# A three-stage kernel whose last stage finds its places, shares, first rows and constants on the chip, runs the first attention without mixed weights in between, and mixes weights behind its first products

**Profile.** The page is one execution under the profiler, slowest core; times in us unless marked ns, Lnnn a source line. Parts: engine busy times, 40 slices in busy tenths (PEclk is TensorE's granted clock), DMA queues, the critical chain, the costliest instruction groups (busy, mean ns, idle before and its releaser), DMA issues. The chain is left out here.

```text
span 1510.5 us, 18612 instructions
## 1 busy us (share of the span) xinstructions
PE 1269.6 (84%) x6433; PEld 698.4 (46%) x6434; DVE 982.7 (65%) x1328; ACT 584.0 (39%) x945; POOL 570.5 (38%) x370
## 2 busy tenths in 40 slices
PE   7786877788667747979998567999999999999998
PEld 3444534545444423435777333444445444544443
DVE  6898999999999957695665456645453435333222
ACT  4556855846766722434444233421121012101000
POOL 0766975985897605626664202000200020000000
PEclk8885985796557967989999878999999999999999
DMA  6001103103010046457654424211400030000000
GB/s 241 4 15 56 56 15 112 56 1 113 1 56 28 0 156 231 131 163 240 192 174 146 178 84 153 70 57 43 125 0 1 0 126 1 0 1 28 1 0 28
DMA packets 47008, 116.53 MB, mean 77 GB/s; under 512 B 6964, under 2 KB 8244, under 8 KB 45656
## 3 DMA queue, kind: packets, MB, share of 16 engines
q1 hardware_dynamic: 38952, 88.57, 16.7%
q0 software_dynamic: 7984, 27.01, 6.3%
HBM read 84.20 MB, written 31.36 MB: 77 GB/s over the span
## 5 line engine op out<-in xcount | busy, mean ns | idle before, releaser
L296 POOL TENSOR_TENSOR s_drive<-s_du,s_b_all 128x1024 f32<-128x1024 f32 x128 | 303.1, 2384 | 135.9 <-DVE s_state L566 97.5
L566 DVE TENSOR_TENSOR_SCAN s_state<-scan_decay,s_drive 128x1024 f32<-128x1024 f32 x128 | 290.6, 2275 | 5.0 <-POOL s_drive L296 2.8
L699 PE MATMUL scan_turned<-s_ident,s_state 128*128 128x128 f32 x1024 | 190.8, 340 | 85.0 <-DVE s_acc L578 66.0
L699 PEld LDWEIGHTS scan_turned<-s_ident,s_state 128*128 128x128 f32 x1024 | 151.3, 176 | 161.7 <-DVE s_state L566 108.8
L436 ACT ACTIVATE scan_decay<-s_delta,s_a_neg 128x511 f32<-128x511 f32 x256 | 165.9, 682 | 135.1 <-DVE s_state L566 134.5
L1958 DVE SCALAR_TENSOR_TENSOR f_hid<-ffn_u,f_sg 128x512 f32<-128x512 f32 x64 | 44.2, 691 | 226.6 <-PE ffn_u L2083 226.6
L2083 PE MATMUL ffn_g<-f_xt,f_wg 128*128 128x512 f16 x768 | 179.4, 384 | 12.4 <-DVE f_hid L1958 11.0
L2092 PE MATMUL ffn_out<-f_wo,f_h 128*128 128x512 f16 x768 | 175.6, 379 | 1.4 <-DVE f_wo L1888 1.4
L2083 PE MATMUL ffn_u<-f_xt,f_wl 128*128 128x512 f16 x768 | 176.2, 379 | 0.0
L578 DVE SCALAR_TENSOR_TENSOR s_acc<-scan_turned,s_c_col,s_acc 128x512 f32<-128x512 f32 x224 | 156.5, 733 | 21.7 <-PE scan_turned L699 19.7
L1838 ACT ACTIVATE f_sg<-ffn_g 128x512 f32<-128x512 f32 x64 | 38.2, 597 | 320.2 <-PE ffn_g L2083 320.2
(11 more groups left out here) (229 smaller groups left out, 1679.3 us busy)
## 6 DMA issues: line engine op xcount, KB each, us to landing
expert_out_scratch<-m_xs SPq DMA_DIRECT2D x39, 256.0 KB, 2.1
s_b_all<-b_rows_scratch SPq DMA_DIRECT2D x4, 2048.0 KB, 7.2
s_b_all<-b_rows_scratch SPq DMA_DIRECT2D x4, 1536.0 KB, 8.0
m_raw_up<-w_up SPq DMA_DIRECT2D x10, 512.0 KB, 5.2
m_raw_dn<-w_down SPq DMA_DIRECT2D x10, 512.0 KB, 6.7
s_xs<-x SPq DMA_DIRECT2D x4, 1024.0 KB, 5.6
x_scratch<-s_xs SPq DMA_DIRECT2D x4, 1024.0 KB, 4.3
m_xs<-x_scratch SPq DMA_DIRECT2D x4, 1024.0 KB, 12.7
```

The source lines that it names most:

```text
L296: nc.gpsimd.tensor_tensor(drive[:, k % RING], du[:, b % 2, 2 * j:2 * j + 2, :], b_all[:, n, :].unsqueeze(1).broadcast_to([P, 2, L]), ALU.m ...
L566: nc.vector.tensor_tensor_scan(dst, by, add, 0.0, ALU.mult, ALU.add).then_inc(scan_done, 1)
L699: mm = nc.tensor.transpose(dst[:, e * P:(e + 1) * P], src(e), ident[:])
```

**Starting point.**

| what | value |
|---|---|
| time, median of 3 runs | 1503.19 us (1502.09 to 1511.15) |
| profiled execution: time / span | 1512.36 us / 1510.5 us |
| granted TensorE clock, mean of the span | 0.881 |
| PE / DVE / ACT / POOL busy, whole span | 84% / 65% / 39% / 38% |
| last stage: first DMA issue | 847.09 us |
| last stage: first up product of row 0 | 919.87 us |
| last stage: row 0's tiles, up to its first final addition | 919.87 to 1077.44 us |

**Computes.**

```python
x = x + tanh(g_xattn[0]) * ssm(ctx_1024, layernorm(x), ...)          # stage 1: selective scan
x = x + tanh(g_ffn[0]) * moe(layernorm(x), ...)                      # stage 2: 8 experts, top 2, one shared
# stage 3: attention, then a gated feed-forward with a Walsh-Hadamard transform
q = ctx_1024 @ Wq.T + bq;  k = ctx_1024 @ Wk.T + bk                  # (4, 512, 128)
att = softmax(q @ k.T)                                               # (4, 512, 512)
x = x + tanh(g_xattn[1]) * (layernorm(x) contracted with att)
h = fwht(silu(layernorm(x) @ W1.T) * (layernorm(x) @ W3.T))          # 2048 wide
x = x + tanh(g_ffn[1]) * (h @ W2.T)                                  # x: (4, 512, 512)
```

**Modification.** Places, shares and the rows of batch row 0 stay in SBUF from the expert stage on, in a structure `Kept`; their stores and loads fall away. Context of row 0, weights of query and key, biases, identity, Hadamard matrix and gates are loaded during the expert stage, into room shared with the expert stage's raw weights. The first attention uses six more PSUM banks, runs its product in one piece, takes the exponential from PSUM and normalises on ScalarE; statistics are taken row tile by row tile. Of the 16 mixed weight tiles, four follow the first attention product and twelve stand among the first four tiles of row 0 (after an up or a down product); the steps of row 1's attention come one or two tiles later. The rest of the diff renames buffers (`xs[:, b]` to `xs[b]`) and splits `norm_of` and `add_experts` into parts.

```diff
+class Kept:
+    EARLY = 9
+    def __init__(self, nc, stack):
...
+        self.x0 = sb("x0", [P, LT, D])
+        self.where = sb("where", [P, 2, TT], U32)
+        self.gate = sb("gate", [P, 2, TT])
+        sizes = (CT * L, CT * P, CT * P, P, P, 2, 2)
+        self.early = sb("early", [P, sum(sizes)])
...
+        self.ctxs, self.w_q, self.w_k = (part.rearrange("p (c n) -> p c n", c=CT) for part in parts[:3])
+        self.ident, self.hada, self.b_qk, self.gates = parts[3:]
...
@@ moe_block
+        raw_up = [kept.early[:, 0:2 * DT * P].rearrange("p (t q) -> p t q", t=2), sb("raw_up", [P, 2, DT * P])[:]]
+        xs = [kept.x0, *(xs_rest[:, b] for b in range(B - 1))]
-        scaled = sb("scaled", [P, 2, TT])
+        scaled = kept.gate
-        where_u = sb("where_u", [P, 2, TT], U32)
+        where_u = kept.where
+        y = xs_rest[:, B - 2, LT - 2:LT]
...
-                if g % ST == 0 and g:
+                if g % ST == 0 and g > ST:
                     send_x1s(g // ST - 1)
...
-            sp.wait_ge(where_done, 1)
-            sp.dma_start(routes, where_u[:]).then_inc(routes_out, 16)
-            sp.wait_ge(scaled_done, 1)
-            sp.dma_start(scales, scaled[:]).then_inc(routes_out, 16)
             send_x1s(B - 1)
+            sp.wait_ge(split_hi, 2 * len(ORDER))
+            sp.wait_ge(split_lo, 2 * len(ORDER))
+            for dst, src in kept.next_stage(w):
+                sp.dma_start(dst, src).then_inc(kept.early_in, 16)
@@ ffn_block: places in the schedule
-    EXPERTS_AT, NORM2_AT, QK_AT, ENERGY_AT, EXP_AT, XQ_AT, PROBT_AT, PRODUCT_AT, NORM3_AT, XT_AT = 0, 1, 1, 2, 4, 5, 7, 9, 10, 12
+    FIRST_AT = dict(experts=2, norm2=3, qk=3, energy=4, exp=6, xq=6, probT=8, product=10, norm3=11, xT=13)
+    LATER_AT = dict(experts=0, norm2=1, qk=1, energy=2, exp=4, xq=5, probT=7, product=9, norm3=10, xT=12)
+    MIX_UP, MIX_DOWN = {0: (4, 5), 1: (6, 7), 2: (10, 11), 3: (14, 15)}, {1: (8, 9), 2: (12, 13)}
@@ PSUM banks of the attention's uses
-        def bank(use):
-            return prep[use % 2]
+        four = (prep[0], prep[1], bank_g, bank_u)
+        first_use = (bank_g, bank_u, *bank_out, *four, *bank_out, *four, *four)
+        def bank(use, b):
+            return prep[use % 2] if b else first_use[use]
...
+        def mix_bank(t):
+            return bank_out[t] if t < LT else prep[t % 2]
@@ DMA queue
-            sp.dma_start(where[:], routes).then_inc(routes_in, 16)
-            sp.dma_start(gate[:], scales).then_inc(routes_in, 16)
-            load(0)
-            for dst, src in ((w_q[:], "w_q"), (w_k[:], "w_k"), (b_qk[:, 0:1], "b_q"), (b_qk[:, 1:2], "b_k"),
-                             (ident[:], "ident"), (hada[:], "hadamard")):
-                sp.dma_start(dst, w[src]).then_inc(consts, 16)
...
-            for t in range(FT):
-                if t == FT // 2:
-                    raw_of(0)
-                    raw_of(1)
-                if t >= 4:
-                    sp.wait_ge(mix_done, t - 3)
-                sp.dma_start(raw_mix[:, t % 4], w_mix[:, t, :]).then_inc(mix_in[t % 4], 16)
+            raw_of(0)
+            mix_of(range(LT))
+            raw_of(1)
+            raw_of(2)
+            mix_of(range(LT, 2 * LT))
             load(1)
+            raw_of(3)
+            mix_of((8, 9))
+            raw_of(4)
+            mix_of((10, 11, 12, 13))
+            raw_of(5)
+            mix_of((14, 15))
@@ GpSimd
-            pool.wait_ge(routes_in, 32)
@@ ScalarE, before the tiles
+            def normalise_first():
+                for i in range(LT):
+                    act.wait_ge(inv_done, i + 1)
+                    nc.scalar.activation(prob[:, i, :], prob[:, i, :], ACT.Copy, scale=inv[:, i:i + 1]).then_inc(prob_done, 1)
             qk_of(0)
-            copy_energy(0, range(LT))
-            mix(0)
-            copy_xq(0, range(DT))
-            exp_of(0)
-            copy_probT(0, range(LT))
-            mix(1)
             split(0)
-            mix(2)
+            exp_of(0)
+            normalise_first()
+            copy_xq(0, range(DT))
+            copy_probT(0, range(LT))
+            mix(range(LT))
             turn_hi(0, range(DT))
@@ VectorE, before the tiles
-            dve.wait_ge(routes_in, 32)
-            add_experts(0)
-            norm_of(0, 0, x2_done, LT)
-            max_of(0, range(LT))
+            for i in range(LT):
+                add_expert(0, i)
+                ins = stats_of(0, x2_done, i + 1, i)
+                if 0 < i < LT - 1:
+                    max_of(0, (i - 1,))
+            variance(ins)
+            max_of(0, (LT - 2, LT - 1))
+            norm_of(0, 0)
+            inverse_first()
+            split(0)
             xq_lo(0, range(DT))
-            normalise(0)
             probT_lo(0, range(LT))
-            mix(0)
-            x3_of(0, (0, 1))
-            mix(1)
-            split(0)
-            x3_of(0, (2, 3))
-            norm_of(1, 0, x3_done, LT)
+            for i in range(LT):
+                x3_of(0, (i,))
+                ins = stats_of(0, x3_done, i + 1, i)
+            variance(ins)
+            norm_of(1, 0)
+            mix(range(LT))
             turn_lo(0, range(DT))
-            mix(2)
@@ TensorE, before the tiles
-            pe.wait_ge(consts, 16 * CONSTS)
+            pe.wait_ge(kept.early_in, 16 * kept.EARLY)
             queries(0)
             energies(0, range(LT))
-            mix(0)
             turn_x(XQ, 0, 0, range(DT))
             turn_prob(0, range(LT))
-            product(0, (0, 1))
-            mix(1)
-            product(0, (2, 3))
-            mix(2)
+            product(0, range(LT))
+            mix(range(LT))
             turn_x(XT, 1, 0, range(DT))
@@ TensorE, the tiles of batch row 0
-                    if b == 0 and t == 1:
-                        mix(3)
-                    if t == 1:
-                        if b:
-                            pe.wait_ge(out_done, LT * b)
-                        else:
-                            pe.wait_ge(mix_lo, FT)
+                    if b == 0:
+                        mix(MIX_UP.get(t, ()))
+                    if t == 1 and b:
+                        pe.wait_ge(out_done, LT * b)
                     if t:
+                        if b == 0:
+                            pe.wait_ge(mix_lo, max(t, LT))
                         tile_down(t - 1, (t - 1) % 2, b, first=t == 1, last=t == FT)
+                    if b == 0:
+                        mix(MIX_DOWN.get(t, ()))
```

More of the change, by code:

```diff
@@ L12 @@
+import itertools
 from contextlib import ExitStack
@@ L785, in _, with sb, next_stage, moe_block @@
             sum_of(NS - 1)
-def moe_block(nc, w, x1, x1s, xn_rows, expert_out, routes, scales, w_mix):
+class Kept:
+    EARLY = 9
+    def __init__(self, nc, stack):
+        def sb(name, shape, dt=F32):
+            return stack.enter_context(nc.sbuf_tensor("kept_" + name, shape, dt))
+        self.early_in = stack.enter_context(nc.semaphore("kept_early_in"))
+        self.x0 = sb("x0", [P, LT, D])
[3 more added lines that the diff above has]
+        self.early = sb("early", [P, sum(sizes)])
+        ends = list(itertools.accumulate(sizes))
+        parts = [self.early[:, end - size:end] for size, end in zip(sizes, ends)]
+        self.ctxs, self.w_q, self.w_k = (part.rearrange("p (c n) -> p c n", c=CT) for part in parts[:3])
+        self.ident, self.hada, self.b_qk, self.gates = parts[3:]
+    def next_stage(self, w):
+        return ((self.ctxs, w["ctx_t"][0].rearrange("(c p) l -> p c l", p=P)), (self.w_q, w["w_q"]), (self.w_k, w["w_k"]),
+                (self.b_qk[:, 0:1], w["b_q"]), (self.b_qk[:, 1:2], w["b_k"]), (self.ident, w["ident"]), (self.hada, w["hadamard"]),
+                (self.gates[:, 0:1], w["g_xattn"][1:2].partition_broadcast(P)),
+                (self.gates[:, 1:2], w["g_ffn"][1:2].partition_broadcast(P)))
+def moe_block(nc, w, x1, x1s, xn_rows, expert_out, w_mix, kept):
     ORDER = [NE, NE + 1] + list(range(NE))
@@ L1027, in _ @@
             sp.wait_ge(y_free[1], 16 * (RT // 2) + 16)
-            sp.wait_ge(routes_out, 32)
         @block.gpsimd
@@ L1684, in read_last @@
                 eng.wait_ge(qk_done, 2 * b + use + 1)
+            elif use < XQ and b == 0:
+                eng.wait_ge(exp_done, use - ENERGY + 1)
             elif use < XQ:
-                eng.wait_ge(energy_done, LT * b + use - ENERGY + 1)
+                eng.wait_ge(energy_done, LT * (b - 1) + use - ENERGY + 1)
             elif use < PROBT:
@@ L1780, in split, with mix @@
                 nc.scalar.activation(wl[:, 0, t].rearrange("p c q -> p (c q)"), raw[:, t % 2, 1], ACT.Copy, scale=WS).then_inc(split_hi, 1)
-            def mix(group):
-                for t in range(4 * group, 4 * group + 4):
+            def mix(tiles):
+                for t in tiles:
                     act.wait_ge(mix_done, t + 1)
-                    nc.scalar.activation(wo[:, 0, t, :], bank_out[t % 4][:], ACT.Copy, scale=MIX).then_inc(mix_hi, 1)
```

(97 more changed lines are left out.)

171 lines of the change are left out of this document (88 added, 83 removed).

**Outcome.** The kernel now needs 1.4% less time.

| | before | after |
|---|---|---|
| median of the runs timed together | 1507.17 us (1502.09 to 1512.17) | 1487.78 us (1484.81 to 1493.52) |
| ratio, 95% interval | | 0.9862 (0.9835 to 0.9889) |
| profiled execution: time / span | 1512.36 / 1510.5 us | 1485.89 / 1484.1 us |
| granted TensorE clock, mean of the span | 0.881 | 0.901 |
| last stage: first instruction to first up product | 72.79 us | 52.96 us |

The kernel became 1.4% faster. The two profiled spans differ by 26.4 us, more than the medians do (19.4). Of these 26.4, 18.6 lie in the last stage (663.42 to 644.81 us), 1.1 in the expert stage (298.07 to 296.95) and 6.7 in the first stage, which the change does not touch. So stretches are compared from each kernel's own start of the last stage (its first instruction, a memset on GpSimd, at 847.08 before and 839.29 after).

A forecast was written before the change was run, and what follows sets the result against it. The last stage's opening was taken as a serial chain across engines, with TensorE the bound from there. 20 us saved there, 7 given back and 3 less idling made net 16: 1487 us, range 1481 to 1494.

The forecast's parts named there:

- The sum for the opening: Last stage's start to first up product: savings at the norm, before, in and after the attention product, together 20 us.
- The term that failed: Opening, up to the first norm's end: some 4.3 us earlier, without the wait for places and with earlier statistics.
- The statistics: Behind the last gather, before the first norm: statistics taken as each row tile arrives save about 1.5 us.
- The wait's 2.9 us: At the first gather: its 2.90 us wait for the loaded places and shares goes.
- From norm to product: First norm to attention product: 17.5 us before; normalising passes, evictions and their ends on VectorE remain, 9 us; 8.5 us saved.
- The product: First attention product, undivided: two times 5.34 us, or 13.3 us if its first half runs slow; 4.6 us saved.
- The doubt: First half of the attention product: it might again run slow, as 7.96 us did, making the product 13.3 us.
- The last piece: Attention product's end to first up product: shorter statistics and four banks for the turn save about 2.5 us.
- Given back: Row 0's tiles: eight more mixed tiles at 0.90 us of TensorE each, 7 us; idling shrinks by 3 us.
- The way to a slower kernel: Whole kernel: about 1507 us if mixed tiles cost serial passes and the gathers gain nothing; slower given chance 0.04.
- two conditions: Twelve mixed tiles each cost ScalarE and VectorE passes, 1.3 us apiece; gathers gain nothing because raw weights share DMA engines.

The follow-up runs named there:

- the loads put back: Changed kernel with places and shares stored and loaded again, other kept or early-loaded data loaded at the last stage's start; ratio to the kernel before 0.9922.
- its one variant: Kernel before with only the data kept or loaded ahead; order of the attention, two banks and mixed weights' places as before; ratio to the kernel before 0.9980.

**Why the prediction was right.**

The prediction was 1487 us in a range of 1481 to 1494, 16 us below the time known then (1503.19); measured were 1487.78 us and, against the runs of the kernel before timed with it (1507.17), 19.4 us less (ratio 0.9862, interval 0.9835 to 0.9889). That the figure came out within a microsecond is partly luck: the saving was larger than forecast, 18.6 us in the last stage of the profiled executions, while the median of the kernel before went from 1503.19 to 1507.17 us with one run added to the three known.

The main cause: the last stage's opening, the chain across all engines from the stage's first instruction to the first up product, took 52.96 us instead of 72.79. Of these 19.8 us, 15.4 lie between the end of the first norm and the end of the attention product (34.05 us before, 18.67 after): the maxima and exponentials left that way, the turns no longer wait for each other's PSUM banks, and the product runs undivided. Undone one at a time, these three cost the opening 6.1 us (maxima and exponentials again behind the first norm), 7.7 us (the first attention again on two PSUM banks) and 3.4 us (the product again divided by four mixed tiles). What is kept on the chip or loaded ahead is the smaller part: alone it shortened the opening by 3.6 us, and taken out of the changed kernel it made it 7.0 us longer. The parts do not add up to 19.8, since they act on each other.

- The sum for the opening was 20 us and 19.8 were measured. That is near by cancellation: one term was 2.8 us too large, three were 0.8, 1.5 and 0.5 us too small.
- The term that failed: the first norm 4.3 us earlier, 2.9 of them because its gathers no longer wait for the places, about 1.5 by statistics taken as each row tile arrives. Measured were 1.5 in all. The statistics held: from the last addition of the experts' rows to the end of the norm 4.7 us passed instead of 6.2. The wait's 2.9 us came to nothing: the gathers were issued 2.3 us earlier and the additions began 1.8 us earlier, but they ended where they had, 19.5 us after the stage's start. Two things took the gain. The first pair of gathers landed 7.9 us behind its second gather's issue, as it shares the DMA engines with the weights' loads, which are issued in the same microseconds; with those loads held until two pairs were in, it landed in 3.6 us, yet the norm came only 0.6 us earlier, as the later pairs then shared with the weights. The Trainium skill, page "DMA: Bandwidth & Descriptors", section "Issuing engines are not separate DMA queues", says that transfers started by different engines run on the same 16 DMA engines and interleave. The trace agrees: GpSimd's first pair landed 4.3 us sooner once the sync engine's loads were held. And VectorE now has statistics and two maxima between the additions: these took 9.6 us without a pause, where they had taken 7.8 with 1.7 of waits in them. With the maxima and exponentials behind the norm, it came 1.9 us earlier. With the old order of work and of loads, and only the data kept and loaded ahead, it came 3.6 us earlier than before.
- From norm to product 8.5 us were forecast as saved and 9.3 measured; the passes named (four normalising, eight evictions on ScalarE) are what remains, at 8.2 us.
- The product was forecast at 4.6 us less and took 6.1 less. The doubt was its first half: before, it took 7.96 us instead of 5.34, at a granted clock of 0.66. After, all of it ran at 1.00, in 10.51 us. With the first attention on two banks, TensorE ran its turns at a granted 0.50 and the product's first 4.9 us at 0.57, and the product took 12.59 us. It is not the share of idle time ahead that tells the two apart: with the exponentials late TensorE was busy 7.4 of 16.1 us between norm and product, at 0.53, against 7.8 of 13.1 with two banks, and yet the product took 10.51 us. What the rows show is this: where the product was fast, TensorE had run its last turns in one piece (5.1 us after the change, 3.7 with the exponentials late); where it was slow, before the change and with two banks, they came in pieces of under 2 us with waits of 0.65 us between. The Trainium skill, page "TensorE: Matmul & The Clock Gate", section "What's actually happening", says that the throttled clock is the default and activity releases it; these rows agree with it. No run changed the pieces alone, so that they decide is not shown.
- The last piece, to the first up product, was forecast at 2.5 us less and measured at 3.0.
- Given back in the tiles of batch row 0: 4 us net were forecast (7 for eight more mixed tiles, less 3 of idle time), 2.7 measured: TensorE's work rose by 5.1 us, its idle time fell by 2.4. The waits that went are one of 1.49 us behind the experts' additions, as forecast, and one of 0.94 us that a pair of mixed tiles now fills. The eight tiles cost their 6.9 us; the first up product, which before ran at a granted 0.64 (4.27 us for 12 matmuls, 2.77 after), gave 1.5 back, which the forecast had left out. With the loads put back it took 4.05 us behind the same TensorE work, so these 1.5 us are not shown to be the change's own.
- The way to a slower kernel had two conditions. ScalarE's and VectorE's passes over mixed weights, serial in TensorE's order, did not occur: TensorE's idle time in row 0's tiles was 2.54 us. That the gathers gain nothing did come true in effect, as said above, but it was worth only the 2.9 us of their term.

**What to carry to other kernels.**

Ahead of a stage bound by one engine, cost the opening as a chain across engines and look for work on it that needs none of the late data: here the exponentials, which need only the context, hid beside the gathers. Then check that the reordered engine does not put an early wait in front of late work: with the constants loaded late, one maximum held VectorE 3.4 us although the next gathers had landed. A transfer issued earlier gains only what the other transfers of those microseconds leave it, and only as far as the engine that reads it has no other work put in between.

**What the runs showed of the hardware.**

The first stage, whose code all these kernels share, took 541.6 to 543.0 us in four of the eight profiled executions and 548.2 to 549.6 us in the other four. The kernel before and its one variant had the longer stage; of the kernel after and its five variants four had the shorter and two the longer, those with the gathers held first and with the exponentials late, whose changes lie in the last stage alone. The instruction counts are the same; the granted clock differs. The windows table over that stage, in an execution of the kernel after and in one of the kernel before:

```profile
0.00:542.34 542.34, 397.29 (x1616) 247.09 (x1617) 504.62 (x477) 339.70 (x487) 382.28 (x203) 0.79 0.15 55
```

```profile
0.00:549.01 549.01, 406.93 (x1616) 251.70 (x1617) 504.65 (x477) 339.58 (x487) 382.53 (x204) 0.77 0.15 54
```

TensorE's busy time is 9.6 us longer at the lower granted clock, and VectorE's, ScalarE's and GpSimd's is the same. The changed kernel with its gathers held first had its longer first stage at 0.77 too. What chooses between the two was not tried. A change worth 5 us in the last stage is therefore better read from that stage's own span than from a single time.

The same shows on a small scale. From the attention product to the first up product, TensorE's rows of the kernel after and of the one with the loads put back start at the same distances from each other, to 0.01 us; the first up product then took 2.77 us at a granted 1.00 in the one and 4.05 us at 0.67 in the other. These rows do not show what chose between the two.
